# Gated cross-attention with a routed FFN: keys and values in four pieces, context loaded turned, second maxima and exponentials earlier in each step

**Profile.** The page is one execution under the profiler, slowest core; times in us unless marked ns, Lnnn a source line. Parts: engine busy times, 40 slices in busy tenths (PEclk is TensorE's granted clock), DMA queues, the critical chain, the costliest instruction groups (busy, mean ns, idle before and its releaser), DMA issues.

```text
span 673.4 us, 20731 instructions
## 1 busy us (share of the span) xinstructions
PE 633.1 (94%) x6078; PEld 550.2 (82%) x6078; DVE 502.6 (75%) x1815; ACT 466.4 (69%) x1206; POOL 445.4 (66%) x572
## 2 busy tenths in 40 slices
PE   4999999999999999999999988999999999999991
PEld 2777877777777777778778768899999999999991
DVE  5567678898887777777888776777766666677886
ACT  3466667777777777777777767766545555578887
POOL 6334444357776777776677777777777777666663
PEclk9999999999999999999999999999999999999996
DMA  5122461172252322322112522345323333366788
GB/s 116 23 55 48 125 175 23 23 186 44 44 111 48 75 46 42 73 47 47 35 36 44 89 61 69 84 108 124 104 80 90 86 90 87 89 182 177 199 240 256
DMA packets 108329, 61.96 MB, mean 92 GB/s; under 512 B 62546, under 2 KB 97748, under 8 KB 108244
## 3 DMA queue, kind: packets, MB, share of 16 engines
q1 hardware_dynamic: 99024, 42.96, 28.8%
q0 software_dynamic: 8768, 17.86, 8.0%
q10 hardware_dynamic: 452, 0.15, 0.1%
HBM read 30.33 MB, written 24.07 MB: 81 GB/s over the span
## 4 chain that ended last, share of the span: by engine, by line
PE 81%; DVE 8%; issue 6%; ACT 3%; DVEq 1%; POOL 0%; ACTq 0%; POOLq 0%
PE pair_ps L1577 16%; PE pair_ps L1424 7%; PE av_ps L1441 7%; PE s_ps L1414 6%; PE s_ps L1391 5%; PE s_ps L1561 4%; PE s_ps L1562 4%; PE s_ps L1563 4%; PE av_ps L1438 4%; PE misc_ps L1506 4%; PE misc_ps L1467 3%; PE pair_ps L1484 3%; PE misc_ps L1508 2%; PE misc_ps L1544 2%; PE pair_ps L1428 2%
## 5 line engine op out<-in xcount | busy, mean ns | idle before, releaser
L703 POOL DMA_INDIRECT expert_out<-late,row_now x142 | 150.8, 1062 | 55.7 <-issue 36.9
L681 POOL DMA_INDIRECT routed<-soon x128 | 129.8, 1014 | 33.5 <-issue 31.7
L857 ACT ACTIVATE late<-s_ps,late 128x256 f32<-128x256 f32 x284 | 111.2, 475 | 58.6 <-PE s_ps L1563 58.4
L1577 PE MATMUL pair_ps<-late 128*128 128x128 f32 x1136 | 138.2, 275 | 0.3 <-ACT late L857 0.3
L1577 PEld LDWEIGHTS pair_ps<-late 128*128 128x128 f32 x1136 | 132.8, 192 | 0.6 <-ACT late L857 0.5
L650 POOL TENSOR_TENSOR rstd<-mean_var,half_power 128x2 f32<-128x2 f32 (+1 forms) x69 | 49.2, 713 | 113.6 <-DVE mean_var L1106 112.4
L962 DVE TENSOR_REDUCE mx<-s_ps 128x8 fp32r<-128x616 f32 x128 | 102.2, 799 | 14.2 <-PE s_ps L1391 12.4
L759 ACT ACTIVATE soon<-pair_ps 128x512 f32<-128x512 f32 x128 | 76.4, 597 | 39.1 <-PE pair_ps L1424 36.9
L1561 PE MATMUL s_ps<-km 128*128 128x256 f32 x284 | 86.7, 305 | 0.0
L1424 PE MATMUL pair_ps<-ident,soon 128*128 128x128 f32 x512 | 81.3, 282 | 0.7 <-ACT soon L759 0.7
L1562 PE MATMUL s_ps<-km 128*128 128x256 f32 x284 | 80.7, 284 | 0.0
(11 more groups left out here) (208 smaller groups left out, 1455.5 us busy)
## 6 DMA issues: line engine op xcount, KB each, us to landing
late<-routed SPq DMA_DIRECT2D x71, 129.0 KB
soon<-expert_out SPq DMA_DIRECT2D x16, 512.0 KB, 4.8
km<-kst SPq DMA_DIRECT2D x248, 19.2 KB
xs<-in_x SPq DMA_DIRECT2D x8, 512.0 KB
arena<-in_L_ffn_W SPq DMA_DIRECT2D x2, 2048.0 KB, 10.1
out_x<-xs SPq DMA_DIRECT2D x16, 256.0 KB, 3.9
expert_out<-late,row_now POOLq DMA_INDIRECT x142
soon<-v_rows SPq DMA_DIRECT2D x128, 3.2 KB
```

The source lines that it names most:

```text
L681: nc.gpsimd.indirect_dma_start(out=routed, out_offset=bass.IndirectOffsetOnAxis(ap=nrow[:, d, c, D + 1:D + 2].bitcast(I32), axis=0), in_=n ...
L703: nc.gpsimd.indirect_dma_start(out=expert_out, out_offset=bass.IndirectOffsetOnAxis(ap=row_now[:, u, s_:s_ + 1], axis=0), in_=yb[:, u, s_, ...
L857: nc.scalar.activation(hT[:, v, c, :], st_ps[:, v, c // 2, (c % 2) * TILE:(c % 2 + 1) * TILE], ACT.Gelu_apprx_tanh, bias=wbuf[:, v, O_B1 + ...
L1577: last = nc.tensor.matmul(pair_ps[:, u % 2, s_ * D:(s_ + 1) * D], hT[:, u % 2, c, s_ * 128:(s_ + 1) * 128], wbuf[:, u % 2, O_W2 + c * D:O_ ...
```

**Timings so far.**

- median of 3 runs: 676.75 us (675.2 to 676.76)
- the profiled execution: 675.13 us, span 673.4 us
- PE busy: 633.1 us, 94%
- DVE busy: 502.6 us, 75%
- ACT busy: 466.4 us, 69%
- POOL busy: 445.4 us, 66%
- chain that ended last: PE 81%, DVE 8%, issue 6%, ACT 3%

**Computes.**

```python
def attention(q, kv):                       # one batch: q 128x128, kv 77x64
    qh, kh, vh = q @ Wq + bq, kv @ Wk + bk, kv @ Wv + bv      # in 16 heads of 8
    attn = softmax(einsum('bhqd,bhkd->bhqk', qh, kh) / sqrt(8))
    return concat(attn @ vh) @ Wo + bo
x = x + tanh(g_xattn[0]) * attention(layernorm(x), ctx_512)
gate = softmax(layernorm(x) @ Wg + bg)      # top 2 of 8, their weights normalised
x = x + tanh(g_ffn[0]) * sum_e combine_w[e] * (gelu(layernorm(x) @ W1[e] + b1[e]) @ W2[e] + b2[e])
```

**Modification.** The context comes into the kernel with its 64 columns first, and is loaded straight into `ctxT` (65 x 308 for a quad, double-buffered; row 64 is ones); the transposes on TensorE and their copy on ScalarE are gone. Keys are made in two halves of two batches each (phases 0 and 1), values likewise (phases 2 and 3); the first quad, ahead of the first step, is made whole in phases 1 and 2. In a step's order VectorE takes the second maximum ahead of the key and value copies and norms, TensorE subtracts it ahead of the projections, and ScalarE makes the second exponentials ahead of the query copy. Semaphore counts of keys and values go by two per quad, and the next context load is issued behind the key masks and waits for the values of the quad before in its buffer.

```diff
-        ctx_rows = sb("ctx_rows", [KV, 2, CB, DC + 1])
-        ctxT = sb("ctxT", [DC + 1, CB * KV])
+        ctxT = sb("ctxT", [DC + 1, 2, CB * KV])
...
+        def quad_piece(k, phase):
+
+            if isinstance(k, int) and k < 0:
+                return (phase == 1, 0, CB, 2) if phase in (1, 2) else None
+            first = phase % 2 * (CB // 2)
+            return phase < 2, first, first + CB // 2, phase % 2 + 1
+
...
             def load_ctx(c, u):
                 if c >= 2:
-                    sp.wait_ge(ctxT_ps, c - 1)
-                src = ctx_in[c * CB:(c + 1) * CB]
-                sp.dma_start(ctx_rows[:, u, :, 0:DC], src.rearrange("b p d -> p b d")).then_inc(ctx_rows_in[u], 16)
+                    sp.wait_ge(v_ps, 2 * c - 2)
+                sp.dma_start(ctxT[0:DC, u, :], ctx_in[:, c * CB:(c + 1) * CB, :].rearrange("d b k -> d (b k)")
+                             ).then_inc(ctx_in_now[u], 16)
...
+                mask_keys(c, c % 2)
                 if c + 2 < QUADS:
                     load_ctx(c + 2, c % 2)
-                mask_keys(c, c % 2)
                 place_values(c, c % 2)
                 if c in (2, 3, 5, 7):
...
                 if has_quad(k):
                     c, pair, phase = quad(k, u, turn)
                     buf = 1 - u // CB
-                    if phase == 0:
-                        act.wait_ge(ctxT_ps, c + 1)
-                        at(act, v_ps, c)
-                        nc.scalar.activation(ctxT[:, :], misc_ps[0:DC + 1, 0:CB * KV], ACT.Copy).then_inc(ctxT_sb, 1)
-                    if phase == 1:
-                        act.wait_ge(k_ps, c + 1)
-                        at(act, km_in[buf], km_count(buf, pair))
-                        nc.scalar.activation(kst[:, buf, 0, :], misc_ps[:, 0:CB * KV], ACT.Copy).then_inc(kh_done, 1)
-                    if phase == 2:
-                        act.wait_ge(v_ps, c + 1)
-                        if isinstance(c, int) and c == 0:
-                            act.wait_ge(masks_made, 9)
-                        at(act, av_done, 8 * c - 8)
-                        nc.scalar.activation(
-                            v_pairs[0:HI, buf, :, :, 0].rearrange("p b x d c -> p (b x) (d c)"),
-                            misc_ps[0:HI, :].rearrange("p (a s c) -> p a s c", s=2, c=CT)[:, :, 0],
-                            ACT.Copy).then_inc(v_even_done, 1)
-                        at(act, v_in[u // CB], (turn + 1) * V_IN)
-                        nc.scalar.activation(
-                            v_rows[0:HI, :, :, 1].rearrange("p b x c -> p (b x) c"),
-                            misc_ps[0:HI, :].rearrange("p (a s c) -> p a s c", s=2, c=CT)[:, :, 1],
-                            ACT.Copy).then_inc(v_odd_done, 1)
+                    if quad_piece(k, phase):
+                        keys, j0, j1, pieces = quad_piece(k, phase)
+                        new = 2 if j1 - j0 == CB else 1
+                        now = slice(j0 * KV, j1 * KV)
+                        if keys:
+                            act.wait_ge(k_ps, 2 * c + pieces)
+                            if j0 == 0:
+                                at(act, km_in[buf], km_count(buf, pair))
+                            nc.scalar.activation(kst[:, buf, 0, now], misc_ps[:, now], ACT.Copy).then_inc(kh_done, new)
+                        else:
+                            act.wait_ge(v_ps, 2 * c + pieces)
+                            if isinstance(c, int) and c == 0:
+                                act.wait_ge(masks_made, 9)
+                            if j0 == 0:
+                                at(act, av_done, 8 * c - 8)
+                            rows_ps = misc_ps[0:HI, j0 * D:j1 * D].rearrange("p (a s c) -> p a s c", s=2, c=CT)
+                            nc.scalar.activation(
+                                v_pairs[0:HI, buf, j0:j1, :, 0].rearrange("p b x d c -> p (b x) (d c)"),
+                                rows_ps[:, :, 0], ACT.Copy).then_inc(v_even_done, new)
+                            if j0 == 0:
+                                at(act, v_in[u // CB], (turn + 1) * V_IN)
+                            nc.scalar.activation(
+                                v_rows[0:HI, j0:j1, :, 1].rearrange("p b x c -> p (b x) c"),
+                                rows_ps[:, :, 1], ACT.Copy).then_inc(v_odd_done, new)
                 if has(k, 2):
                     turned(k - 2, 1)
                 if has_turn(k):
@@ -797,13 +803,14 @@
                     act.wait_ge(av_done, 2 * k - 2)
                     at(act, back_ps, k - 2)
                     nc.scalar.activation(oT[:, :], av_ps[:, 0:2 * T], ACT.Copy).then_inc(sums_sb, 1)
+                if has(k, 1):
+                    exponentials(1)
                 if has(k, 0):
                     act.wait_ge(proj_ps, k + 1)
                     at(act, s_done, 2 * k - 2)
                     nc.scalar.activation(qst[:, u % 2, 0, :], misc_ps[:, 0:T], ACT.Identity,
                                          bias=bq_col[:, 0:1]).then_inc(qh_done, 1)
                 if has(k, 1):
-                    exponentials(1)
                     turned(k - 1, 0)
                 if has_group(k, u) and u == 5:
                     g = group(u, turn)
...
                     if has_quad(k):
                         c, _, phase = quad(k, u, turn)
                         buf = 1 - u // CB
-                        if phase == 1:
-                            dve.wait_ge(kh_done, c + 1)
-                            nc.vector.tensor_tensor(kst[:, buf, 1, :], misc_ps[:, 0:CB * KV], kst[:, buf, 0, :].bitcast(F32),
-                                                    ALU.subtract).then_inc(k_done, 1)
-                        if phase == 2:
-                            dve.wait_ge(v_ps, c + 1)
-                            if c >= 1:
-                                dve.wait_ge(v_in[(c - 1) % 2], ((c - 1) // 2 + 1) * V_IN)
-                            nc.vector.tensor_copy(v_rows[HI:KV, :, :, :, :].rearrange("p b x s (c d) -> p (b x s) c d", c=CH),
-                                                  misc_ps[HI:KV, :].rearrange("p (a d c) -> p a c d", d=DK, c=CH)).then_inc(v_rows_done, 1)
+                        if quad_piece(k, phase):
+                            keys, j0, j1, pieces = quad_piece(k, phase)
+                            new = 2 if j1 - j0 == CB else 1
+                            now = slice(j0 * KV, j1 * KV)
+                            if keys:
+                                dve.wait_ge(kh_done, 2 * c + pieces)
+                                nc.vector.tensor_tensor(kst[:, buf, 1, now], misc_ps[:, now], kst[:, buf, 0, now].bitcast(F32),
+                                                        ALU.subtract).then_inc(k_done, new)
+                            else:
+                                dve.wait_ge(v_ps, 2 * c + pieces)
+                                if j0 == 0 and c >= 1:
+                                    dve.wait_ge(v_in[(c - 1) % 2], ((c - 1) // 2 + 1) * V_IN)
+                                nc.vector.tensor_copy(
+                                    v_rows[HI:KV, j0:j1, :, :, :].rearrange("p b x s (c d) -> p (b x s) c d", c=CH),
+                                    misc_ps[HI:KV, j0 * D:j1 * D].rearrange("p (a d c) -> p a c d", d=DK, c=CH)).then_inc(v_rows_done, new)
 
                 def norms():
                     if has_norm(k):
@@ -1121,6 +1133,8 @@
                     turned(k - 2, 1)
                 if has_group(k, u) and u == 3:
                     places(group(u, turn))
+                if has(k, 1):
+                    maxima(1)
                 if k < 0:
                     norms()
                     first_stats()
@@ -1130,8 +1144,6 @@
                     norms()
                 if k == -2:
                     rest_masks()
-                if has(k, 1):
-                    maxima(1)
                 if has_group(k, u):
                     routing_mid(group(u, turn))
                 if has(k, 0):
...
                         projections_read(k - 1)
                     elif k > FIRST:
                         quad_read(k - 1, (u - 1) % XB, -1)
-                    if phase == 0:
-                        pe.wait_ge(ctx_rows_in[buf], pair * 16 + 16)
-                        for j in range(CB):
-                            last = nc.tensor.transpose(misc_ps[0:DC + 1, j * KV:(j + 1) * KV], ctx_rows[:, buf, j, :],
-                                                       ident[0:KV, 0:KV])
-                        last.then_inc(ctxT_ps, 1)
-                    if phase == 1:
-                        if isinstance(k, int) and k < 0:
-                            pe.wait_ge(k_weights_in, 32)
-                        nc.tensor.matmul(misc_ps[:, 0:CB * KV], wk[:, :], ctxT[:, :], start=True, stop=True).then_inc(k_ps, 1)
-                    if phase == 2:
-                        if isinstance(k, int) and k < 0:
-                            pe.wait_ge(wv_done, 2)
-                        for j in range(CB):
```

(65 more changed lines are left out.)

**Predicted.** The prediction took TensorE to bound attention. Net +0.8 us in each of 15 quads (+12), VectorE's tail +1 to +3, start and context loads -1 to -4, summed to about +10 us: 686 us, range 672 to 693.

**Effect.** Slower: a run takes 2.4% more time than it did.

The changed kernel takes 692.13 us (median of 4 runs, 691.54 to 692.81); the kernel before, beside it, 676.13 us. The ratio is 1.024, 95% interval 1.022 to 1.026: slower by 16 us. The profiled execution spans 689.8 us against 673.4 us.

A forecast was written before the change was run, and what follows sets the result against it.

The forecast's parts named there:

- The bank as a gate: PSUM bank shared with the projections: key and value work may start only once the logits of the step before are read.
- The size of the wait: Key and value pieces on TensorE: a wait of some 0.37 us in all four steps, 1.5 us per quad.
- Which engine makes it late: Projections on TensorE end 0.37 us later, so the query copy does too; ScalarE's exponentials before it end no earlier.
- Two halves cost the same as one whole: Keys (0.77 us) and values (1.08 us) on TensorE: cutting them in halves leaves their sum.
- What is won: TensorE in attention: about 0.7 us per quad, from context transposes (0.48 us) and 0.16 us of idle time filled.
- The start: Start of the kernel and shorter context loads: -1 to -4 us.
- The first maxima and VectorE's tail: VectorE starts its tail later and may delay the first maximum in steps of heavy routing: +1 to +3 us.
- The other side: Attention: bank reads do not gate TensorE, early exponentials and maxima remove other waits, 665 us; faster by over 0.3%: 0.24.

**Why the prediction was right, and where its sum was off.**

The main cause of the 16 us is the new order of the step. Keys and values are written to the PSUM bank that also holds the projections, so they must wait until the query, the output and the logits are read. With the subtraction of the second maxima ahead of the projections, and the second exponentials ahead of the query copy, this reading ends later while TensorE is done no later. With the old order put back on all three engines, and pieces and turned context kept, the kernel took 670.9 us in place of 692.1; the kernel before with the new order alone took 696.5 us in place of 676.0. Most of it is TensorE's part: two kernels that differ only in whether the subtraction stands ahead of the projections took 687.8 and 672.9 us, so it costs some 15 us of the 21. ScalarE's exponentials ahead of the query copy add 4 us, VectorE's early maximum 0 to 2.

The direction and the mechanism of the forecast were right. Its 10 us were 6 too few, and 692.1 us lies near the upper end of its range: one term was left out, and others were off both ways.

- **The bank as a gate** (the prediction: a piece may start only once the logits of the step before are read, a chain that fitted exactly before the change): right. In the middle of attention the changed kernel waits 52 times for the logits, 19.3 us in all; before, no such wait was among the large ones. The Trainium skill, PSUM — Partial Sum Buffer, section "PSUM bank collisions raise a hardware error", asks that PSUM be guarded by bank and 32-partition quadrant, not by address. The kernel keeps to that: pieces and projections are ordered as users of one bank, and that ordering is what the wait is made of. No run here shows a collision.
- **The size of the wait** (0.37 us in each of four steps, from the length of the subtraction): the size came out, 19.3 / 52 = 0.37 us, but in part by luck. With ScalarE's order put back, so that the subtraction acts without the exponentials, the wait is 15.6 / 51 = 0.31 us; the rest is the exponentials'. The step grew by less than the wait: the new order made a quad (four steps) 1.31 us longer, timed from query copy to query copy, where the forecast had 1.5.
- **Which engine makes it late** (the projections set the query copy, and the exponentials on ScalarE end no earlier): right in the main. With ScalarE's order alone put back, the query copy starts 0.02 us after the last projection and the kernel took 687.8 us. In the changed kernel itself the exponentials end last, by a little: ScalarE goes from them to the query copy without a wait, and this is the 4 us that come back.
- **Two halves cost the same as one whole** (the prediction: the cut leaves their sum): wrong, and this is the step that failed most. A half of the keys took 0.51 us and a half of the values 0.65 us also where nothing was waited for; whole they took 0.77 and 1.08 us. That is 2 x 0.51 + 2 x 0.65 - 0.77 - 1.08 = 0.47 us per quad, 7 us over 15 quads, left out of the sum.
- **What is won** (0.7 us per quad from the transposes, 0.48, and the filled wait, 0.16): before the cut is paid it was somewhat more. The empty step, the fourth of a quad before the change, took 5.52 us where the others without their key, value and context work come to 5.17 to 5.20, so filling it was worth about 0.33 us, and the idle time of 0.16 us was too low a price for it. That makes 0.81 us per quad, of which the cut takes 0.47: 0.34 are left. The quad became 0.33 us shorter (23.40 to 23.07), and pieces and turned context alone gained 5 us, ratio 0.9933.
- **The start** (1 to 4 us gained at the start of the kernel and from shorter context loads): this did not come. The first query copy started at 16.3 us, before the change at 15.2, and the fourth at 35.6 against 34.7. With the old order put back the first was about as late (16.2), but the fourth came at 33.5: some 1 us can be had there, and the new order took it.
- **The sum again**, with the terms as one stretch of the traces shows them: 1.31 x 15 = 20 us for the order and 0.47 x 15 = 7 for the cut, less 0.81 x 15 = 12, is 15 us; with the 1 us by which the first query copy is late it is the measured 16.
- **The first maxima and VectorE's tail** (1 to 3 us for VectorE being late): plausible, and partly seen as a wait, but not as time on top of the order. In the changed kernel the transpose that waits for VectorE's copy of turned weights lost 3.5 us in 60 to 440 us, against 2.8 us before. Yet from the 7th to the 59th query copy, steps of heavy routing among them, a step took 6.208 us with the new order and 5.881 with the old: 1.31 us per quad, as in the quiet stretch. With the pieces moved behind the scores, where the bank no longer holds them, this wait grew to 6.1 us and the kernel took 683.9 us: half of the loss came back, where all of it was expected. Behind the bank stands a second wait from the same late query copy.
- **The other side** (exponentials and maxima ready early take other waits out, 665 us): this did not happen. The wait for the second exponentials was real, but it cost some 0.33 us in one step of four. The new order gave that up for a wait of 0.37 us in all four.

Open is whether VectorE's order costs anything: with it alone kept the kernel took 672.9 us, with none of the three 670.9, and the intervals of the two overlap. TensorE's part was measured with ScalarE in its old order and VectorE in the new one, ScalarE's on top of both; neither was moved alone in the kernel before.

**What to carry to other kernels.**

Before moving an operation forward on the engine that bounds the time, look for what it pushes back: here a 0.37 us subtraction in front of the projections delayed a chain of one copy on ScalarE and three reads on VectorE, whose end had just met TensorE's need of the bank. A profile without waits at such a place does not mean slack; follow the shared buffer from its last reader to its next writer and compare the two times. And when work is cut to fill gaps, price the pieces from the row of the whole with a fixed part in it, not by halves. The idle time ahead of one instruction can also be too low a price for a wait: compare the length of the whole step with that of a step that does not have it (here 0.33 us against 0.16).

**What the runs showed of the hardware.**

A float32 product with 65 weight rows and 154 columns took 0.51 us of the chain, where 308 columns took 0.77 us: half the columns cost two thirds of the time. Two products of the values, 128 columns each, took 0.65 us where four took 1.08 us. It is not the start after an idle stretch: the same 0.51 to 0.53 us stand behind a wait and behind TensorE's own work. The length of whole steps shows the same: with half of the keys in it a step was 0.24 to 0.25 us shorter than with all of them, with half of the values 0.44 to 0.46. Why is left open.
